# Edge counts in twelve two-bit fields over 540 columns, edge blocks shared by pairs of tiles, and the counting tiles written out

### What is the reference?

```python
x, src, dst = ...            # x 6250x256, edges sorted by dst
deg = segment_sum(ones, rows, n) + 1.0
dinv = rsqrt(deg)[:, None]
h = x @ W_in + b_in
for l in range(4):
    msg = segment_sum((h * dinv)[cols], rows, n) * dinv
    global_ctx = mean(h, axis=0) @ Wg[l] + bg[l]
    z = relu((h + msg) @ Wl[l] + bl[l] + global_ctx)
    h = layernorm(z) * gamma[l] + beta[l]
# called as _L0_gnn_ref(_layernorm(x), rows=src, cols=dst, ...), then
# x = x + gnn, and x = x + ffn(layernorm(x)): mean over tokens -> router, top 2 of 8 experts
```

### Which lines change?

Eleven source rows share a field column instead of five source tiles sharing 128: a word set is 540 columns wide (49 tiles x 11, rounded up to a multiple of four) in two halves of 270, with twelve fields. The window is 18 blocks instead of 19. A pair of tiles shares one set of 35 source blocks: the even tile uses blocks 0 to 17, the odd one 18 blocks from `step` on, with `step` between 13 and 17, read into a register of TensorE. `hot_d` has two buffers and is made a tile ahead in one piece. The loop of 8 tiles is gone: all 49 tiles are written out, with constant waits. The row sums that ScalarE accumulated, and their test, are gone. `Wg` is loaded with `Wl` after the counting stage instead of before `x`, since its place now holds the words and masks.

```diff
-WIN = 19
+WIN = 18
+STEP_LO, STEP_HI = 13, 17
+SLOTS = STEP_HI + WIN
+PAIRS = T // 2
+LANES = 11
+PARTS = -(-P // LANES)
+WP = -(-T * LANES // 4) * 4
+HALFP = WP // 2
@@ the blocks, VectorE (the two helpers of the new form, and the old loop)
-                start = dve.value_load(starts[0:1, ds(m, 1)], min_val=0, max_val=COLS - WIN)
-                x_own.done(v.tensor_scalar(drel[:], dstf[:, ds(start, WIN)], tile_base[:, ds(m, 1)], None, ALU.subtract))
-                for j in range(WIN):
-                    if j == PARTS:
-                        hot_part(PARTS, WIN)
-                    dve.wait_ge(hot_used, m * WIN + j + 1)
-                    ins = v.tensor_scalar(hot_s[:, j, :], iota_w[:], src_col[:, ds(start + j, 1)],
-                                          src_w[:, ds(start + j, 1)], ALU.is_equal, ALU.mult)
+            def freed(m, slot):
+                q = m // 2 - 1
+                return 2 * q * WIN + (slot + 1 if slot < STEP_LO else WIN + min(slot - STEP_LO, WIN - 1) + 1)
+            def relative(m):
+                start = dve.value_load(starts[0:1, m:m + 1], min_val=0, max_val=COLS - WIN)
+                v.tensor_scalar(drel[m % 2][:], dstf[:, ds(start, WIN)], tile_base[:, m:m + 1], None,
+                                ALU.subtract).then_inc(drel_ready, 1)
+            def hot_rows(m):
+                if m > 1:
+                    dve.wait_ge(hot_used, (m - 1) * WIN)
+                dve.wait_ge(drel_ready, m + 1)
+                v.tensor_tensor(hot_d[m % 2], rep[:], drel[m % 2][:].unsqueeze(1).to_broadcast([P, P, WIN]),
+                                ALU.is_equal).then_inc(hot_d_ready, 1)
+                if m % 2 == 0:
+                    first_block[0] = dve.value_load(starts[0:1, m:m + 1], min_val=0,
+                                                    max_val=COLS - (SLOTS if m < T - 1 else WIN))
+                slots = range(WIN) if m % 2 == 0 else range(WIN, SLOTS)
+                for at, j in enumerate(slots):
+                    if m > 1:
+                        dve.wait_ge(hot_used, freed(m, j))
+                    v.tensor_scalar(hot_s[:, j, :], iota_w[:, 0:WP], src_col[:, ds(first_block[0] + j, 1)],
+                                    src_w[:, ds(first_block[0] + j, 1)], ALU.is_equal, ALU.mult).then_inc(hot_ready, 1)
-                    if k and j == 4:
+                    if k and at == 6:
                         mask(m - 1, (k - 1) % 2)
+                    if m < T - 1 and at == 9:
+                        relative(m + 1)
+                    if m < T - 1 and at == 12:
+                        hot_rows(m + 1)
@@ spreading the bytes, ScalarE
-                for f in sorted(range(FIELDS), key=lambda f: f % 4):
-                    t0, nt = spans(f)
+                for f in sorted(range(PARTS), key=lambda f: f % 4):
+                    n = min(LANES, P - f * LANES)
-                    ins = a.activation(stage[h][:, t0:t0 + nt, slot, :], masked8[:, f % 4, 0:nt, :, f // 4], ACT.Copy,
+                    counts = masked8[:, f % 4, 0:T * LANES, f // 4].rearrange("p (t s) -> p t s", s=LANES)
+                    ins = a.activation(stage[h][:, :, slot, f * LANES:f * LANES + n], counts[:, :, 0:n], ACT.Copy,
                                        saturate=False)
-                    ins = a.activation(words[:, k % 2, half * HALF:(half + 1) * HALF],
-                                       bank[k % 2 * 2 + half][:, 0:HALF], ACT.Copy,
-                                       accum_out=rowsum[:, ds(m * 2 + half, 1)])
+                    ins = a.activation(words[:, k % 2, half * HALFP:(half + 1) * HALFP],
+                                       bank[k % 2 * 2 + half][:, 0:HALFP], ACT.Copy)
@@ the product, TensorE
+                block = 0
+                if m % 2:
+                    block = pe.value_load(steps[0:1, m // 2:m // 2 + 1], min_val=STEP_LO, max_val=STEP_HI)
+                ready = m // 2 * SLOTS + (STEP_HI if m % 2 else 0)
-                    pe.wait_ge(hot_ready, m * WIN + j + 1)
+                    if j == 0:
+                        pe.wait_ge(hot_d_ready, m + 1)
+                    pe.wait_ge(hot_ready, ready + j + 1)
                     for half in range(2):
-                        ins = mm(bank[k % 2 * 2 + half][:, 0:HALF], hot_d[:, :, j],
-                                 hot_s[:, j, half * HALF:(half + 1) * HALF], start=j == 0, stop=j == WIN - 1)
+                        ins = mm(bank[k % 2 * 2 + half][:, 0:HALFP], hot_d[m % 2][:, :, j],
+                                 hot_s[:, block + j, half * HALFP:(half + 1) * HALFP], start=j == 0, stop=j == WIN - 1)
@@ all tiles written out
-            with eng.Fori(0, MLOOP) as i:
+            for i in range(MLOOP):
                 for k in range(1, 2 * MG + 1):
                     step(i * (2 * MG) + k, k, i)
@@ loads
-            sp.dma_start(Wg_s[:], Wg.rearrange("l (k p) f -> p (l k) f", p=P)).then_inc(wts_in, 16)
             def layer_weights():
                 sp.dma_start(Wl_s, Wl.rearrange("l (k p) f -> p l k f", p=P)).then_inc(wl_in, 16)
+                sp.dma_start(Wg_s, Wg.rearrange("l (k p) f -> p (l k) f", p=P)).then_inc(wl_in, 16)
```

More of the change, by code:

```diff
@@ L48 @@
 HALF = W // 2
-PARTS = 10
 MG = 4
@@ L64 @@
 CAPACITY = float(-(-N * 5 // (4 * EX)))
-DIV = -(-1024 // PK)
+DIV = -(-2048 // LANES)
 CONSTS = 12
@@ L98, in build @@
 def build(nc, x, src, dst, W_in, b_in, Wl, bl, Wg, bg, gamma, beta, Wr, br, W1, b1, W2, b2, fgamma, fbeta, out):
+    assert all(e * DIV >> 11 == e // LANES for e in range(P)) and 2 * PARTS <= 24 and 2 * PAIRS == T - 1
     assert RING * LOOP == T - 1 and 2 * MG * MLOOP == T - 1 and NB <= 2 * 512 and FIELDS <= 10
@@ L137, in build @@
         field = scratch(COLS).bitcast(I32)
+        lane = scratch(COLS).bitcast(I32)
         block_max = scratch(CH)
@@ L155, in build @@
         starts = sb("starts", [1, T], I32)
+        startf = sb("startf", [1, T])
+        stepf = sb("stepf", [1, PAIRS])
+        steps = sb("steps", [1, PAIRS], I32)
         RW = 11136
@@ L165, in work @@
             return part(region, words, RW)
[L166 to L172, removed]
+        hot_s = work(SLOTS * WP // 2).bitcast(BF16).rearrange("p (j s) -> p j s", s=WP)
+        hot_a = work(WIN * P // 2).bitcast(F16).rearrange("p (s j) -> p s j", j=WIN)
+        at[0] = 0
+        ghot_s = work(WIN * W // 2).bitcast(BF16).rearrange("p (j s) -> p j s", s=W)
+        ghot_d = work(WIN * P // 2).bitcast(F16).rearrange("p (s j) -> p s j", j=WIN)
+        gwords = work(W).bitcast(I32)
+        gmasked = work(PLANES * W).bitcast(I32).rearrange("p (k s) -> p k s", s=W)
+        LW = 2 * LAYERS * KC * D + 2 * D
+        later = sb("later", [P, LW])
+        Wx = later[:, 0:LAYERS * KC * D].bitcast(F16).rearrange("p (a l k f) -> p a l k f", a=2, l=LAYERS, k=KC)
+        Wg_s = later[:, LAYERS * KC * D:2 * LAYERS * KC * D].rearrange("p (k f) -> p k f", f=D)
+        hsum = later[:, LW - 2 * D:LW - D]
+        bias = later[:, LW - D:LW]
+        at[0] = 0
+        masked_w = part(later, 4 * WP, LW)
+        masked8 = masked_w.bitcast(U8).rearrange("p (k s b) -> p k s b", k=4, b=4)
+        masked16 = masked_w.bitcast(U16).rearrange("p (k s) -> p k s", k=4)
+        words_w = part(later, 2 * WP, LW)
+        words = words_w.bitcast(I32).rearrange("p (a s) -> p a s", a=2)
+        words16 = words_w.bitcast(U16).rearrange("p (a s) -> p a s", a=2)
+        hot_b = part(later, WIN * P // 2, LW).bitcast(F16).rearrange("p (s j) -> p s j", j=WIN)
+        hot_d = [hot_a, hot_b]
         at[0] = 0
@@ L210, in build @@
         Win_s = sb("Win_s", [P, KC, D])
-        Wx = sb("Wx", [P, 2, LAYERS, KC, D], F16)
-        Wg_s = sb("Wg_s", [P, LAYERS * KC, D])
         bin_s = sb("bin_s", [P, D])
@@ L216, in build @@
         bet = sb("bet", [P, LAYERS, D])
-        rowsum = sb("rowsum", [P, 2 * T])
-        bad = sb("bad", [P, 3])
+        bad = sb("bad", [P, 1])
         flag = sb("flag", [1, 1], I32)
@@ L243, in build @@
         mv2 = sb("mv2", [P, 2])
-        drel = sb("drel", [P, WIN], F16)
+        drel = [sb(f"drel{b}", [P, WIN], F16) for b in range(2)]
         xst = sb("xst", [P, 6])
@@ L252, in build @@
         sd2 = sb("sd2", [P, 1])
-        hsum = sb("hsum", [P, D])
-        bias = sb("bias", [P, D])
         Wr_s = sb("Wr_s", [P, KC, EX])
@@ L285, in build @@
         hot_ready = sem("hot_ready")
+        drel_ready = sem("drel_ready")
+        hot_d_ready = sem("hot_d_ready")
         hot_used = sem("hot_used")
@@ L383, in build @@
         block = ctx.enter_context(nc.Block())
-        CX = 3
+        CX = 2
         CT = 9
@@ L407, in tiles3, with columns_all @@
             step(T - 1, LOOP, 0, LAST)
-        def columns(eng, step):
+        def columns_all(step):
             step(0, 0, 0)
-            with eng.Fori(0, MLOOP) as i:
+            for i in range(MLOOP):
                 for k in range(1, 2 * MG + 1):
@@ L603, in _ @@
             dve.sem_inc(out_ready, SUP)
-            v.memset(eps_c[:], EPS)
```

(84 more changed lines are left out.)

### Where does the old version spend its time?

The page is one execution under the profiler, slowest core; times in us unless marked ns, Lnnn a source line. Parts: engine busy times, 40 slices in busy tenths (PEclk is TensorE's granted clock), DMA queues, the critical chain, the costliest instruction groups (busy, mean ns, idle before and its releaser), DMA issues.

```text
span 3297.5 us, 56169 instructions
## 1 busy us (share of the span) xinstructions
PE 3125.1 (95%) x17421; PEld 1816.3 (55%) x17421; DVE 1983.3 (60%) x5304; ACT 849.6 (26%) x1934; POOL 70.7 (2%) x168
## 2 busy tenths in 40 slices
PE   5888888699999999999999999999999999979998
PEld 4666666344444444444444444444444444468887
DVE  7999999755545545545554545555566666645554
ACT  4677777511111111111111111111111111123322
POOL 0000000000000000000000000000000000000010
PEclk9899998799999999999999999999999999989999
DMA  4222122321222222222212222222222222110000
GB/s 135 80 80 80 53 68 80 107 68 68 76 70 68 68 68 68 74 72 68 68 68 69 72 74 68 68 68 73 74 85 79 79 79 84 64 36 17 19 17 17
DMA packets 134135, 225.42 MB, mean 68 GB/s; under 512 B 12277, under 2 KB 106596, under 8 KB 134018
## 3 DMA queue, kind: packets, MB, share of 16 engines
q1 hardware_dynamic: 131666, 217.53, 20.4%
q0 software_dynamic: 2352, 6.40, 0.8%
HBM read 178.17 MB, written 45.74 MB: 68 GB/s over the span
## 4 chain that ended last, share of the span: by engine, by line
PE 92%; issue 2%; DVE 2%; ACT 1%; DMA 1%; SPq 1%; DVEq 0%; ACTq 0%; POOL 0%; POOLq 0%
PE bank L1361 62%; PE bank L1231 9%; PE bank L1441 5%; PE bank L1435 5%; PE bank L1319 4%; PE bank L1249 2%; PE bank L1217 2%; PE bank L1309 1%; PE bank L1247 1%; PE bank L1255 1%; DMA tab<-in_x 1%; DVE region L670 1%; PE bank L1242 0%; DVE region L701 0%; ACT tab L1120 0%
## 5 line engine op out<-in xcount | busy, mean ns | idle before, releaser
L1361 PE MATMUL bank<-tab,region 128*128 128x512 f16 x9604 | 2143.3, 379 | 11.2 <-DMA region<-adjacency 11.0
L1361 PEld LDWEIGHTS bank<-tab,region 128*128 128x128 fp8e4 x9604 | 940.4, 98 | 1063.0 <-DVE tab L790 17.6
L1231 PE MATMUL bank<-region 128*128 128x320 bf16 x1862 | 315.5, 319 | 50.1 <-DVE region L670 48.6
L670 DVE TENSOR_SCALAR region<-iota_w,src_col,src_w 128x640 bf16<-128x640 int16 x931 | 361.3, 438 | 0.0
L1043 ACT ACTIVATE tab<-region 128x640 fp8e4<-128x640 uint8 x490 | 307.3, 712 | 19.1 <-DVE region L701 19.1
L891 DVE SCALAR_TENSOR_TENSOR region<-bank,c_back,bias 128x256 f32<-128x256 f32 x196 | 94.8, 484 | 351.3 <-PE bank L1319 351.3
L1231 PEld LDWEIGHTS bank<-region 128*128 128x128 f16 x1862 | 232.0, 144 | 124.3 <-DVE region L670 96.4
L1147 ACT ACTIVATE sd<-mv,eps_c 128x1 f32<-128x1 f32 x196 | 57.7, 295 | 811.9 <-DVE mv L898 811.9
L886 DVE TENSOR_TENSOR region<-bank,region 128x256 f16<-128x256 f32 x196 | 83.2, 425 | 286.5 <-ACT region L1143 286.5
L1143 ACT ACTIVATE region<-bank 128x256 f16<-128x256 f32 x196 | 75.3, 384 | 566.8 <-PE bank L1309 566.8
L1435 PE MATMUL bank<-tab 128*128 128x384 f32 (+1 forms) x544 | 178.2, 487 | 2.6 <-DMA b_s<-in_L_ffn_b 2.6
(11 more groups left out here) (194 smaller groups left out, 2141.6 us busy)
## 6 DMA issues: line engine op xcount, KB each, us to landing
region<-adjacency SPq DMA_DIRECT2D x196, 784.0 KB, 4.3
adjacency<-tab SPq DMA_DIRECT2D x12, 3136.0 KB, 14.0
region<-in_x POOLq DMA_DIRECT2D x48, 128.0 KB, 2.3
out<-region SPq DMA_DIRECT2D x48, 128.0 KB, 1.7
tab<-in_x SPq DMA_DIRECT2D x1, 6016.0 KB
tab<-in_L_ffn_W SPq DMA_DIRECT2D x4, 512.0 KB, 4.4
Wg_s<-in_L_gnn_Wg SPq DMA_DIRECT2D x1, 1024.0 KB
region<-in_L_gnn_Wl SPq DMA_DIRECT2D x1, 1024.0 KB, 5.5
```

What stands on the lines that cost most here:

```text
L670: ins = v.tensor_scalar(hot_s[:, j, :], iota_w[:], src_col[:, ds(start + j, 1)], src_w[:, ds(start + j, 1)], ALU.is_equal, ALU.mult)
L1231: ins = mm(bank[k % 2 * 2 + half][:, 0:HALF], hot_d[:, :, j], hot_s[:, j, half * HALF:(half + 1) * HALF], start=j == 0, stop=j == WIN - 1)
L1361: ins = mm(acc[a][:, :], A_s[:, a, m, :], tab[:, here + m, :], start=m == 0, stop=m == T - 1)
```

### How long did it take before?

| what | before |
|---|---|
| median of 3 runs | 3293.0 us |
| the profiled execution's own time | 3299.24 us |
| span of the profile | 3297.5 us |
| TensorE busy | 3125.1 us (95%) |
| VectorE busy | 1983.3 us (60%) |
| ScalarE busy | 849.6 us (26%) |
| multiply of the counting stage (L1231) | 315.5 us busy, 1862 instructions |
| one-hot blocks of the source (L670) | 361.3 us busy, 931 instructions |
| spreading the bytes (L1043) | 307.3 us busy, 490 instructions of 128x640 |
| multiply with the adjacency (L1361) | 2143.3 us busy, 9604 instructions |
| mean granted clock of TensorE | 0.976 |

### Did it help?

New time over old: 0.9733, so faster.

| what | before | after |
|---|---|---|
| median | 3293.8 us (4 runs) | 3205.61 us (4 runs, 3202.43 to 3210.56) |
| ratio to before | | 0.9733, 95% interval 0.9717 to 0.975 |
| span of the profiled execution | 3297.5 us | 3208.6 us |
| transposes of the second and of the last tile | 55.5 us, 598.4 us | 50.5 us, 506.1 us |
| pace of the counting tiles (the mean of the 47 steps between them) | 11.55 us | 9.69 us |

What follows compares the result with a forecast made beforehand. VectorE bounds the counting stage before; after, three engines near 9 us give 9.7 us per tile. 1.9 us times 49 is 92 us, plus 3 us from Wg: 3293 - 95 = 3198 us, 8 in 10 between 3160 and 3240 us.

Steps and rivals of the forecast that it cites:

- VectorE sets the pace before: Counting stage of the kernel before: VectorE sets the pace, busy 95.8 us of 100, against 86.2 for TensorE and 74.7 for ScalarE.
- The sum for VectorE, 9.1 us per tile: Counting tiles: VectorE's work falls from 11.1 to about 9.1 us through cheaper blocks, masks and destination rows and no seams.
- the source blocks by their columns, from 7.4 to 5.8 us: VectorE per tile: 17.5 blocks for 19, at 540 columns for 640, bring the source blocks from 7.4 to about 5.8 us.
- the destination rows were to save 0.3 us: VectorE per tile: making the destination rows in one piece saves perhaps 0.3 us.
- the seams of the loop: Counting loop: its seams show as waits for issue of about 0.3 us per tile, which go when written out.
- TensorE 8.8 and ScalarE 8.7 us per tile: Counting tiles: TensorE at 8.8 us with multiplies at about 5.1 for 6.35; ScalarE about 8.7 us, dropped row sums offsetting spreading.
- the 6.9 forecast: ScalarE per tile: twelve pieces for ten take spreading from 6.5 to about 6.9 us, at 0.84 ns per element.
- The feared cost of writing in runs of 11 bytes: ScalarE's spreading: over 9 us per tile, ring past 11.8, time near 3305 us; slower by over 0.2% given 0.03.
- What binds at 9.7 us: Counting tiles: three engines near 9 us plus what they lose on each other give 9.7 us per tile.
- the ring that the prediction had named: ScalarE's ring in counting: words, first mask, spreading, next product's end; handovers add some 0.5 to 1 us.
- The load of Wg: Before the first tile: taking Wg's 1 MB out ahead of the 24.3 us load of x gives back 3 us.
- the layers and the feed-forward block: After the counting stage: layers and feed-forward stay as they were, Wg loading beside Wl under VectorE's and ScalarE's scaling work.

### Why was the prediction right, and where its steps missed?

**The main cause.** The kernel fell from 3293.8 to 3205.6 us because VectorE, which set the pace of the 49 counting tiles, lost its stops at the loop's seams and got less to do in each tile, until another limit took over. Written out without its loop, and with nothing else changed, the kernel before took 3267.5 us (27 us less). With the 540 columns as well it took 3235.6 us (another 32), VectorE busy all of the time in both. The last 30 us come from the rest of the change: 17.5 blocks to a tile for 19, destination rows of 18 for 19, made a tile ahead, and the later load of Wg. These were not run one by one. From the trace, 1.5 blocks at the 0.34 us from one block to the next are 0.5 us per tile, and the rows fell from 2.1 to 1.35 us; together they take 1.2 us off VectorE, of which the pace shows 0.5 (10.21 to 9.69 us, some 25 us over 49 tiles), as the ring below ends the gain.

**VectorE sets the pace before: right.** It was busy 95.8 us of 100, and with the seams gone 299.4 of 300. That alone is no proof, as 96 of 100 after the change shows. What shows it is that the multiplies waited for its blocks (28.3 us in 350), and that work taken off VectorE alone gave time: in the written-out kernel of 540 columns and 19 blocks, where VectorE was busy all of the time, destination rows that were faster by 0.25 us per tile gave 7.7 of the 12 us that they add up to over 49 tiles.

**The sum for VectorE, 9.1 us per tile: right in total (9.2 measured), wrong in its terms.** Two errors cancelled, so the total was in part luck. The prediction scaled the source blocks by their columns, from 7.4 to 5.8 us. They cost 6.3 (198.1 us over 31.3 tiles), because a block went only from 437 to 414 ns: most of its time does not depend on the columns. With only the columns changed it went from 436 to 403 ns, 33 ns for 100 columns. The Trainium skill, "VectorE: DVE Perf Modes", section "The perf-mode tier table (the rule you actually need)", has `tensor_scalar` on bf16 in SBUF in a fourfold mode; the instruction here reads and writes two-byte numbers too, int16 and bf16. With the 0.96 GHz that the same page of the Trainium skill gives, four columns in a cycle are an estimated 26 ns for 100 columns; the 23 and 33 ns of the two traces lie about it. Against that, the destination rows were to save 0.3 us and saved 0.7. And the seams of the loop were put at 0.3 us per tile, about 15 us in all, the waits on VectorE that the rows show. They were worth 27 us: TensorE stood longer than VectorE at each (6.6 us for 3.0), and its granted clock was still at 0.50 for the first 2 to 3 us of its work behind three of the seams and for some 9 us behind the other two. Eight tiles with one of the three seams among them took 92 us, with one of the two 95.5, for 87.1 written out.

**Why the destination rows got faster: the prediction's reason failed.** It put the saving down to making them in one piece. With the rows made in two pieces again the kernel after took 3203.5 us, no more than in one; the pieces took 820 and 686 ns for 1354, so the one piece gave about 0.15 us of the 0.7. The piece of 1280 elements took 820 ns where it had taken 1059. The rows used to lie 19 two-byte numbers apart. With 20 in their place, and nothing else changed in the written-out kernel of 540 columns and 19 blocks, a piece of ten fell from 1056 to 806 ns, a piece of nine stayed at 1043 ns, and the kernel took 3228.0 us for 3235.6. The Trainium skill, "Vector Engine (DVE) Microarchitecture Reference", section "Performance modes — why throughput varies by op and dtype", says of the mode that takes two elements at a time that alignment to four bytes makes no difference for two sources, and that a pair of elements may span two rows of odd length. The measurement decides for this shape (a comparand repeated in every row, rows with or without a gap): 1280 elements took 1056 ns at the odd pitch and 806 at the even one, a quarter less, and 9 in a row gained nothing from the even pitch.

**TensorE 8.8 and ScalarE 8.7 us per tile: right.** They measured 8.8 and 8.6, and spreading 7.0 for the 6.9 forecast. The feared cost of writing in runs of 11 bytes is small: 539 elements took 691 ns, where the slope between 512 elements (615 ns) and 640 (723 ns) in runs of 128 gives an estimated 638. That is some 50 ns more for an instruction.

**What binds at 9.7 us: the size was right, the ring was another.** The prediction named words, first mask, spreading and the end of the next product. The trace shows spreading, degree sums, mean, transposes, the copy of the transpose, spreading: 9.45 us round, 9.7 to 10.0 where TensorE's granted clock falls for a stretch (0.83 to 0.9), 9.69 on average. Two steps, from 156 and from 177 us on, took 11.2 and 11.1 us; the granted clock there is 0.80 and 0.77. With the transposes put ahead of the degree sums and the mean the kernel took 3188.5 us and the pace fell to 9.27 us, so this ring did bind. ScalarE then waited for VectorE's masks instead (14.0 us in 300), a wait of the ring that the prediction had named. With 120 of 128 destination rows left out, which relieved VectorE of 36 us in 300, the kernel after took 3207.7, so VectorE, busy 96 us of 100, no longer bound.

**The load of Wg: right as far as the trace shows.** With Wg's load moved behind the counting stage, the load of x ends 2.8 us earlier (38.9 us for 41.7), for 3 forecast; this was not run alone. Behind the counting stage, Wg beside Wl costs at most 1.2 us: from the last product that adds to the mean to the first product with Wg it is 40.3 us for 39.1.

**The time.** 3198 us was forecast, 3205.6 came, inside the range. Of the 7.6 us between, some 3 are in that 1.2 us and in 2.1 us more in the layers and the feed-forward block (2650.5 us from the first product with Wg to the end of the profiled span, for 2648.4), which the sum left as they were; the rest is not resolved, the runs themselves spread over 8 us.

### What carries over to other kernels?

An engine's share of busy time, even 96 of 100 us, does not say that it sets the pace: look for a ring of waits among the other engines, in which each wait occurs once per tile, and try one change of order before taking work away. Scale a short instruction by its slope between two sizes and not by its size; here a sixth fewer columns took 5 to 8% off it. Keep the rows of two-byte operands even in length and in pitch, even if a number has to be left unused, and look at a loop's seam for what it does to the engines behind it as well as for its own wait.

### What did the runs show of the hardware?

- A comparison of 128 rows of two-byte numbers with a broadcast row on VectorE: 10 in a row at a pitch of 19 took 1056 ns, at 20 it took 806 and at 18 it took 820 ns; 9 in a row took 1039 ns at a pitch of 19 and 1043 at 20; 18 in a row at 18 took 1354 ns and 8 took 686 ns.
- The seam of a loop of eight tiles stopped VectorE for up to 3.1 us and TensorE for up to 6.8 us, five times. The DMA that writes the adjacency was running at the seams (share 1.01, 284 GB/s at the one shown). By itself it stops nothing: at 85 to 95 us, between two seams, it ran as full (1.02, 290 GB/s) with VectorE busy all 10 us. Whether the wait is the fetch of the loop's code, and whether that DMA lengthens it, was not tried. Written out, the same stage shows next to no such wait.
- ScalarE's spreading took 691 ns for 539 elements in runs of 11 bytes, some 50 ns over the 638 estimated from 512 and 640 elements in runs of 128 (615 and 723 ns).
